# Linear attention on one core: block products, state read and state update cut into 32-column groups, the update issued behind the next tile's first key projection

## What was changed

The block products, the state read and the state update each had one matmul per head with 128 stationary columns. Each becomes four matmuls per head with 32 stationary columns, each writing its own 32 partitions of the result. For the block products only the 32 queries that go with the 32 keys are moved (the blocks are 16 tokens long), so the result shrinks from 128x1024 to 128x256, and with it the mask and the sum on VectorE. For the state read each group of 32 tokens reads only the state of its own 64-token chunk, so the result is 128x256 and is added in one VectorE instruction where it took two. The state update moves the same 64 columns per head as before; its matmuls are issued after the first key projection of the next tile, ahead of that tile's running sum.

```diff
+PB = 2 * SC
...
-        submask = cf[:, 2 * P:3 * P]
+        submask = cf[:, 2 * P:2 * P + PB]
...
-        eN, eB, kk, qq, qS, kkT, pm = (heads(j) for j in range(3, 10))
+        eN, eB, kk, qq, qS, kkT = (heads(j) for j in range(3, 9))
+        pm = scratch[:, 9, 0:H * PB].rearrange("p (h t) -> p h t", t=PB)
...
                 for h in range(H):
-                    last = nc.tensor.matmul(bank[:, 7, h * 2 * DV:(h + 1) * 2 * DV], qS[:, h, :],
-                                            eS[:, h, :, :].rearrange("p c e -> p (c e)"), start=True, stop=True)
+                    for i in range(P // PB):
+                        tok = slice(i * PB, (i + 1) * PB)
+                        last = nc.tensor.matmul(bank[tok, 7, h * DV:(h + 1) * DV], qS[:, h, tok],
+                                                eS[:, h, i * PB // CH, :], start=True, stop=True)
                 last.then_inc(sems["o_ps"], 1)
+
+            def add_keys(n):
+                pe.wait_ge(sems["vg_in"], n + 1)
+                pe.wait_ge(sems["vbd_in"], n + 1)
+                pe.wait_ge(sems["kkT_in"], 2 * n + 2)
+                for h in range(H):
+                    for i in range(P // PB):
+                        d = slice(i * PB, (i + 1) * PB)
+                        last = nc.tensor.matmul(bank[d, 6, h * 2 * DV:(h + 1) * 2 * DV], kkT[:, h, d],
+                                                vbd[:, h, :, :].rearrange("p c e -> p (c e)"), start=True, stop=True)
+                last.then_inc(sems["u_state"], 1)
...
                 if n:
                     pe.wait_ge(sems["kkT_in"], 2 * n - 1)
                     project(n, Wk, 0, "kt_ps")
+                    add_keys(n - 1)
                     cumsum(n)
...
                 for h in range(H):
-                    last = nc.tensor.matmul(bank[:, 2 + h // HH, (h % HH) * P:(h % HH + 1) * P],
-                                            kk[:, h, :], qq[:, h, :], start=True, stop=True)
+                    for i in range(P // PB):
+                        tok = slice(i * PB, (i + 1) * PB)
+                        last = nc.tensor.matmul(bank[tok, 2, h * PB:(h + 1) * PB],
+                                                kk[:, h, tok], qq[:, h, tok], start=True, stop=True)
                 last.then_inc(sems["p_ps"], 1)
-                pe.wait_ge(sems["vg_in"], n + 1)
-                pe.wait_ge(sems["vbd_in"], n + 1)
-                pe.wait_ge(sems["kkT_in"], 2 * n + 2)
-                for h in range(H):
-                    last = nc.tensor.matmul(bank[:, 6, h * 2 * DV:(h + 1) * 2 * DV], kkT[:, h, :],
-                                            vbd[:, h, :, :].rearrange("p c e -> p (c e)"), start=True, stop=True)
-                last.then_inc(sems["u_state"], 1)
...
+            add_keys(NT - 1)
             pe.wait_ge(ternary, len(raw_parts))
...
-                o = bank[:, 7, :].rearrange("p (h c e) -> p h c e", h=H, c=2)
-                for c in range(2):
-                    r = slice(c * CH, (c + 1) * CH)
-                    last = nc.vector.tensor_tensor(ya[r, :, :], o[r, :, c, :], y1[r, :, :], ALU.add)
-                last.then_inc(sems["o_used"], 1)
+                nc.vector.tensor_tensor(ya[:, :, :], bank[:, 7, 0:VD].rearrange("p (h e) -> p h e", h=H),
+                                        y1[:, :, :], ALU.add).then_inc(sems["o_used"], 1)
...
-                link(nc.vector.tensor_tensor(pm, bank[:, 2:4, :].rearrange("p a (h t) -> p (a h) t", t=P),
-                                             submask[:, None, :].broadcast_to([P, H, P]), ALU.mult))
+                link(nc.vector.tensor_tensor(pm, bank[:, 2, 0:H * PB].rearrange("p (h t) -> p h t", t=PB),
+                                             submask[:, None, :].broadcast_to([P, H, PB]), ALU.mult))
...
-    sub = ((c >= r) & (c // SC == r // SC)).astype(np.float32)
+    rp, cp = r % PB, np.arange(PB)[None, :]
+    sub = ((cp >= rp) & (cp // SC == rp // SC)).astype(np.float32)
```

More of the change, by code:

```diff
@@ L97, in build @@
         Wob = sb("Wob", [P, KC, D])
-        cf = sb("cf", [P, 3 * P + 2 * TT * HD + 4])
+        cf = sb("cf", [P, 2 * P + PB + 2 * TT * HD + 4])
         ident = cf[:, 0:P]
         tril = cf[:, P:2 * P]
-        submask = cf[:, 2 * P:3 * P]
-        cosT = cf[:, 3 * P:3 * P + TT * HD].rearrange("p (t d) -> p t d", t=TT)
-        sinT = cf[:, 3 * P + TT * HD:3 * P + 2 * TT * HD].rearrange("p (t d) -> p t d", t=TT)
-        off_u, off_w = (cf[0:GS + 3, 3 * P + 2 * TT * HD + j:3 * P + 2 * TT * HD + j + 2] for j in (0, 2))
+        submask = cf[:, 2 * P:2 * P + PB]
+        cosT = cf[:, 2 * P + PB:2 * P + PB + TT * HD].rearrange("p (t d) -> p t d", t=TT)
+        sinT = cf[:, 2 * P + PB + TT * HD:2 * P + PB + 2 * TT * HD].rearrange("p (t d) -> p t d", t=TT)
+        off_u, off_w = (cf[0:GS + 3, 2 * P + PB + 2 * TT * HD + j:2 * P + PB + 2 * TT * HD + j + 2] for j in (0, 2))
         identb = sb("identb", [P, P], BF16)
```

## The program it belongs to

```python
def step(S, inp):
    bq, bk, bv, bg = inp
    Bc = jnp.cumsum(bg, axis=1)
    Blast = Bc[:, -1]
    eBlast = jnp.exp(Blast)
    q_exp = bq * eBlast[:, None]
    k_exp = bk * jnp.exp(Blast[:, None] - Bc)
    S_new = eBlast[..., None] * S + jnp.einsum('bchd,bche->bhde', k_exp, bv)
    O_inter = jnp.einsum('bchd,bhde->bche', q_exp, S_new)
    sq = bq.reshape(B, NS, SC, H, DK)
    sk = bk.reshape(B, NS, SC, H, DK)
    sv = bv.reshape(B, NS, SC, H, DV)
    sb = Bc.reshape(B, NS, SC, H, DK)
    P = jnp.einsum('bjmhd,bjnhd->bjmnh', sq * jnp.exp(sb), sk * jnp.exp(-sb))
    P = jnp.where(tril[None, None, :, :, None], P, 0.0)
    colsum = P.sum(axis=2)
    intra = colsum[..., None] * sv
    return (S_new, O_inter + intra.reshape(B, CH, H, DV))
```

## Where the time went without the edit

| | before |
|---|---|
| median of 3 runs | 420.22 us |
| lowest, highest | 418.82, 424.81 us |
| profiled execution, its own time | 420.52 us |
| profiled execution, span | 418.7 us |
| PE busy | 346.8 us (83%) |
| DVE busy | 289.7 us (69%) |
| ACT busy | 198.1 us (47%) |
| chain that ended last, by engine | PE 50%, DVE 34%, ACT 9% |
| mean granted TensorE clock | 0.942 |

### Profiler output for the unedited kernel

How to read it: one execution, slowest core, us unless ns; L and a number is a source line. 1 busy time by engine, 2 the same in 40 slices (tenths; PEclk the granted TensorE clock), 3 DMA queues, 4 the chain that set the end, 5 groups by cost and what they waited for, 6 DMA issues and landing times.

```text
span 418.7 us, 6053 instructions
## 1 busy us (share of the span) xinstructions
PE 346.8 (83%) x2234; PEld 234.3 (56%) x2234; DVE 289.7 (69%) x675; ACT 198.1 (47%) x330; POOL 38.3 (9%) x52
## 2 busy tenths in 40 slices
PE   1899999999999999977797776856776676788797
PEld 1487989879798979843444353443323123234344
DVE  6835777878775977668786577886665565656763
ACT  1448564555465644525135378774433230644250
POOL 3000310101010101010000426220000000000000
PEclk9999999999999999989699989887888887999999
DMA  7940000000000000000000000000000000000002
GB/s 245 321 166 0 2 2 0 2 0 2 0 2 2 0 2 2 1 0 2 0 1 2 0 2 1 2 2 4 2 0 0 4 0 2 2 0 2 19 8 75
DMA packets 7332, 9.16 MB, mean 22 GB/s; under 512 B 1300, under 2 KB 6164, under 8 KB 7304
## 3 DMA queue, kind: packets, MB, share of 16 engines
q1 hardware_dynamic: 7304, 8.79, 6.4%
HBM read 7.64 MB, written 1.05 MB: 21 GB/s over the span
## 4 chain that ended last, share of the span: by engine, by line
PE 50%; DVE 34%; ACT 9%; issue 4%; DMA 1%; SPq 1%; POOL 0%; DVEq 0%; ACTq 0%; POOLq 0%
PE bank L373 10%; DVE nmx L1267 7%; PE bank L487 6%; PE bank L499 5%; PE bank L603 5%; PE bank L385 3%; PE bank L614 3%; PE bank L365 2%; DVE scratch L1168 2%; PE bank L450 2%; DVE region L1176 2%; PE bank L590 2%; PE bank L466 2%; PE bank L473 2%; PE bank L566 2%
## 5 line engine op out<-in xcount | busy, mean ns | idle before, releaser
L891 ACT ACTIVATE scratch<-bank 128x1024 f32<-128x1024 f32 x32 | 31.7, 1025 | 55.2 <-PE bank L590 55.1
L1267 DVE TENSOR_REDUCE nmx<-bank 128x2 f32<-128x512 f32 x64 | 40.1, 680 | 19.4 <-PE bank L566 19.3
L487 PE MATMUL bank<-xnT,W 128*128 128x512 f16 (+1 forms) x192 | 44.7, 387 | 2.0 <-DVE scratch L1168 1.9
L566 PE MATMUL bank<-region 96*128 96x256 bf16 x128 | 24.3, 295 | 19.7 <-DVE nmx L1267 16.5
L373 PE MATMUL bank<-xnT,Wq 128*128 128x128 f32 x256 | 32.0, 279 | 2.4 <-DVE scratch L1118 2.4
L487 PEld LDWEIGHTS bank<-xnT,W 128*128 128x128 f16 (+1 forms) x192 | 18.8, 102 | 26.8 <-issue 9.4
L373 PEld LDWEIGHTS bank<-xnT,Wq 128*128 128x128 f32 x256 | 29.9, 192 | 5.0 <-DVE scratch L1118 4.8
L373 PEld LDWEIGHTS bank<-xnT,Wk 128*128 128x128 f32 x256 | 31.8, 200 | 1.5 <-issue 0.7
L373 PE MATMUL bank<-xnT,Wk 128*128 128x128 f32 x256 | 32.5, 283 | 0.0
L566 PEld LDWEIGHTS bank<-region 96*128 96x128 bf16 x128 | 10.1, 101 | 38.6 <-DVE nmx L1267 30.7
L499 PE MATMUL bank<-W,region 128*128 128x256 f16 x192 | 26.3, 284 | 5.1 <-DVE region L1176 4.9
(11 more groups left out here) (154 smaller groups left out, 693.8 us busy)
## 6 DMA issues: line engine op xcount, KB each, us to landing
Wk<-in_wk SPq DMA_DIRECT2D x1, 1024.0 KB, 7.9
Wq<-in_wq SPq DMA_DIRECT2D x1, 1024.0 KB, 7.9
out<-Xe SPq DMA_DIRECT2D x8, 128.0 KB, 1.7
region<-in_w1t SPq DMA_DIRECT2D x1, 704.0 KB, 8.5
region<-in_w2t SPq DMA_DIRECT2D x1, 704.0 KB, 9.0
region<-in_w3t SPq DMA_DIRECT2D x1, 640.0 KB, 8.9
Xe<-in_x SPq DMA_DIRECT2D x4, 128.0 KB, 2.2
Xe<-in_x SPq DMA_DIRECT2D x1, 512.0 KB, 4.8
```

The lines of the kernel that those rows point to most:

```text
L487: last = nc.tensor.matmul(bank[0:r, up_bank(g) + j, :], w[:, k, m * P:m * P + r], xp[:, k, c * HT:(c + 1) * HT], start=(k == 0 and part == ...
L566: last = nc.tensor.matmul(bank[:, a % 2, h2 * T:(h2 + 1) * T], qkT[0:SK, 2 * g + h2, k0 + qt * P:k0 + (qt + 1) * P], qkT[0:SK, QH + g, k0: ...
L891: nc.scalar.activation(prob[:, u % SLOTS, :, :].rearrange("p k n -> p (k n)"), bank[:, b0:b0 + 2, :].rearrange("p a n -> p (a n)"), ACT.Ex ...
L1267: nc.vector.tensor_reduce(nmx[:, a // 8, 2 * g:2 * g + 2], bank[:, a % 2, :].rearrange("p (h k) -> p h k", h=2), AX_X, ALU.max, negate=Tru ...
```

## Expected

TensorE was taken to bound the attention tiles: 2.9 us saved per tile, less about 0.4 in four tiles and a few tenths everywhere, kept as 2.0 to 2.3, 16 us over nearly eight tiles: 404 us, range 397 to 414.

## Measured

Change in run time: -3.8%.

The changed kernel takes 404.31 us (median of 5 runs, 401.3 to 408.79) against 420.22 us before: a ratio of 0.9616, 95% interval 0.958 to 0.9652, so it is faster by 3.8%. Two of the five runs, the profiled one (408.28 us) among them, were slow ones with a lower granted clock (0.920 and 0.912, the others 0.932 to 0.944), and the ratio leaves them out. So the profiled span of 406.5 us understates the gain. Its lower clock lies behind the attention part, which itself ran at the full clock.

The account below looks back on a forecast made before the run.

Parts of the forecast that it names:

- the rival that the prediction named: In the three groups, no overlap of short matmuls: 3.8 us a group, about 464 us; half way about 417; slower overall 0.08.
- Group cost: TensorE's three groups: 0.06 us a round of four matmuls, 16 rounds, about 1 us each, 2.9 us saved per tile.
- TensorE sets the pace and its time is nearly all on the path: In the eight attention tiles TensorE's matmuls are busy 22.04 of 23 us, VectorE 17.65, so TensorE's savings should count.
- The wait behind the quantisation: In four tiles the next query projection waits for VectorE behind the 1.56 us piece, losing about 0.4 us of the gain.
- The end of the attention part: No separate term: 16 us over nearly eight tiles, with what follows the attention unchanged.
- A falling clock: With less array work the clock could fall and return some microseconds of the gain.
- The move of the update: The update's result comes some 1.3 us later after the block products, using up VectorE's gain before the state.

## Afterwards

### Why the prediction was right, and where it was not

The prediction was 404 us in a range of 397 to 414, faster with a chance of 0.78; measured were 404.31 us and a ratio of 0.9616. The main cause of the measured outcome is that TensorE's three small products run in four 32-column groups side by side: they fell from 35.4 to 15.8 us over six tiles. With this and the single addition of the read state alone, the mask and sum left long and the update left in its old place, the kernel takes 412.25 us and the attention part is 10.5 us shorter. The shorter mask and sum on VectorE bring the other 8 us. That the groups must run side by side is shown by the order of the matmuls: ordered so that neighbours share a column group, the kernel takes 431.24 us, slower than the 420.22 before. This is the rival that the prediction named, matmuls so short that they do not overlap; it gave 464 us at 3.8 us a group, and 417 us at half that. Measured were 1.9 us for the products and for the read and 3.2 us for the update. The rival is real, and the loop order of the change avoids it.

**Group cost: right, a little high.** The prediction took a round of four matmuls, one on each column group, from the value products of the softmax attention, whose rounds of 512 columns take 0.43 to 0.48 us. It scaled this to an estimated 0.06 us a round, about 1 us a group. The products and the read take 0.69 us before the next work starts, 0.043 us a round, and the update, which moves 64 columns, 1.07 us. The saving is 3.3 us per tile instead of 2.9. The Trainium skill says on the page "TensorE: Matmul & The Clock Gate", Part 3, that matmuls on different tiles of the array run at once and start some 4 ns apart; here 64 pairs in 0.69 us are 11 ns a pair, with a load in each. The same page (section "Wait — 56ns, not 53.3ns?") gives a floor of about 25 ns from start to start however few columns are moved. In this case that holds only inside one column group: 1.84 us for 64 pairs are 29 ns with the groups in a row, 11 ns with the groups in turn.

**TensorE sets the pace and its time is nearly all on the path: half right, and this is the step that failed.** The prediction counted the 2.9 us that TensorE saves per tile, less about 0.4 us in the tiles with quantisation, and nothing for VectorE, whose 1.6 us in mask and sum would be used up by the later update. The attention part became 18.6 us shorter. The groups alone, with the long mask and sum and the update in its old place, give 10.5 us of it (the part ends at 176.2 us instead of 186.7). Mask and sum over a quarter of the elements give 8.3 more (167.9), of which 1.7 are a higher clock behind the last value projection, and the move of the update nothing (168.1). The shares hold for this order of the steps; no run has the short mask without the groups.

The time between two rows of a tile with a long piece of quantisation shows why. First the kernel before, then the one with the groups alone (from the value projection to the next query projection, and to the next value projection):

```profile
92.86 1.88 PE L450 MATMUL bank<-Wvg,xnT 128*128 128x512 f32 x4
...
107.35 2.05 PE L373 MATMUL bank<-xnT,Wq 128*128 128x128 f32 x16 [0.79 <-DVE scratch L1118]
...
112.81 1.88 PE L450 MATMUL bank<-Wvg,xnT 128*128 128x512 f32 x4
```

```profile
89.01 1.88 PE L464 MATMUL bank<-Wvg,xnT 128*128 128x512 f32 x4
...
103.37 2.05 PE L374 MATMUL bank<-xnT,Wq 128*128 128x128 f32 x16 [1.43 <-DVE scratch L1125]
...
107.93 1.88 PE L464 MATMUL bank<-Wvg,xnT 128*128 128x512 f32 x4
```

The block products and the update lie in the first stretch, which took 14.49 us and still takes 14.36: TensorE waited for VectorE at its end already before the change, and what it saves there it spends on waiting: 1.40 us for the transposed keys, and 1.43 us instead of 0.79 for VectorE. The state read lies in the second, which fell from 5.46 to 4.56 us. So in these three tiles only the read of TensorE's three groups is on the path, and VectorE's chain through mask, sum, state, quantisation and scaled keys sets the rest. Its shorter mask and sum bring the first stretch to 13.36 us in the changed kernel, 1.0 us of the 1.6 that they save: as the prediction held, a part is used up, since VectorE now waits 0.66 us for ScalarE and 0.42 us for the later update, but not all of it. In the tile behind them, which has no such wait, the groups alone give 1.7 us.

**The wait behind the quantisation: right in kind, wrong in size, and here the sum was lucky.** The prediction took off 0.4 us in four tiles. The fourth piece of quantisation is short and brings no wait, and in the three others it is not 0.4 us of TensorE's saving that is lost but nearly all of the 2.2 us that products and update save. VectorE's shorter work, which the prediction put at nothing, gives 1.0 us back. In the tile shown above the state read gives 0.9 us, the groups 0.1 more in the first stretch and VectorE 1.0. So the saving per tile came out at 2.0 us in the two middle ones (20.14 to 18.13, and 19.95 to 17.92) and between 1.7 and 2.4 in all, 14.4 us over seven, beside the 2.0 to 2.3 that the sum used. That this fits is in part two errors that offset each other.

**The end of the attention part: not counted.** From the last value projection to the last state read it took 15.2 us and now takes 11.5. Of these 3.7 us, 1.1 come from earlier results of VectorE (the transpose of the last normalised output starts 7.2 us behind the value projection instead of 8.3; with the groups alone 8.2) and 1.1 from the last state read itself. The other 1.5 are the clock for the most part: the first eight matmuls of the feed-forward part took 3.18 us before and take 1.89 at the full clock. This is why the attention part gained 18.6 us and not 16.

**A falling clock: not settled.** The prediction named it as a way to lose some microseconds. The attention part kept its clock of 1.00. Behind it the profiled execution had 0.86 where the kernel before had 0.90, and took 6.4 us longer for the same work; with only the update put back in its old place the same part had 0.90 and took 232.3 us, as before the change. The fastest run of the changed kernel, at a mean clock of 0.944, had a span of 399.5 us, which leaves this part about its old length. That the change itself lowers this clock is therefore not shown.

**The move of the update: no gain, as the prediction had it.** Before the run with the update back in its old place I expected 5 us from TensorE's 1.3 us of idling per tile; the idling came (1.40 us) and cost nothing in all, since in the tiles with quantisation TensorE otherwise idled 0.9 to 1.4 us before the query projection, waiting for VectorE.

### What to carry to other kernels

Small products with a 128-column stationary operand took the same time here with 64 moved columns as with 128, which speaks for the weight load as their limit. Cut into four 32-column groups, with neighbouring instructions on different groups, they took 37 to 56% of that time; with neighbours on the same group the products took 94% and the update more than before. A busy share near 100% does not say that an engine's time is on the path: look in each kind of tile for the wait that ends last, and count of a saving only what lies on the stretch that it bounds. Where two engines take turns in a loop, price also the shortening of the one that is not the busiest by what it would do after the other has been shortened: here it was worth 8.3 us of 18.6. Idle time that a placement removes is a gain only if the engine does not idle for something else later in the same round.

### What the runs showed of the hardware

Alternating column groups bring a load and matmul pair of f32 to 11 ns (32 columns moved) and 17 ns (64 columns), against 29 and 49 ns in a row on one column group.

TensorE can stand still with nothing to wait for. With the three groups issued two and three times over, 192 pairs in a row in the block products (5434 pairs in the kernel), it idled 6.2 us in this group over five tiles, up to 1.9 us at a time; with 64 pairs (3386 in the kernel) it did not do so in the attention part. The queue that brings instructions moved 18 packets before, 27 with the change and 43 with the repetitions, of some 16 KB each. The Trainium skill says on the page "Runtime: NRT & Kernel Launch", section "Instruction fetch mechanics", that TensorE's instructions are streamed in blocks of 16 KiB and that the cost of this is mostly hidden; the packet size agrees. If the idle times are this cost, it was not hidden with pairs of 11 ns; that the refill is their cause was not tested.

With the long mask and sum, a wait of 1.95 us of TensorE was once followed by a block of matmuls that took 3.56 us instead of 2.05, at a lower granted clock. The length of the wait alone does not tell: in the same run a wait of 1.75 us was not followed by slower matmuls, and in the kernel before one of 1.48 us was (the eight matmuls of 3.18 us, in a stretch granted 0.65).
